# Two hardware queues for the first tiles, 13 warm-up matmuls and both context products at the start

### What does this kernel compute?

```python
def _L0_cond_ref(x, c, weight, c_weight, bias):
    out = lax.conv_general_dilated(x, weight, window_strides=(STRIDE,), padding=[(PAD, PAD)], dimension_numbers=('NCH', 'OIH', 'NCH'), feature_group_count=GROUPS)
    ctx = jnp.einsum('nd,od->no', c, c_weight)
    out = out + ctx[:, :, None] + bias[None, :, None]
    return out
...
base = x @ W_base.T + b_base
return base + lora_out.reshape(x.shape[:-1] + (W_base.shape[0],))
...
x = x + _L0_ffn_ref(_L0_cond_ref(x, cond_128, ...), ...)
x = x + _L1_ffn_ref(_L1_cond_ref(x, ...), ...)
```

### What does the change do?

Four things move. The first two convolution tiles are issued by ScalarE's queue instead of SyncE's, and the small conditioning tile `cond` between them instead of by GpSimd. The number of warm-up matmuls, which multiply zeros into `mix` before anything has landed, goes from 6 to 13. The second half of the context product runs between the convolutions of tiles 0 and 1 instead of in the middle of step 1, and writes the second half of `acc[1]` instead of `mix`; VectorE's part of it moves up with it. ScalarE casts the first operand half ahead of the last convolution tile and the second half ahead of weight piece 0.

```diff
@@ sync @@
             load_band(0)
-            load_conv(0, 0)
             load_band(1)
-            load_conv(0, 1)
             load_conv(1, 0)
             load_conv(1, 1)
@@ gpsimd @@
-            pool.dma_start(cond[:, :], cond_t).then_inc(s_cond, 16)
@@ scalar @@
+            def load_conv(t, e):
+                g0 = e * GROUPS
+                act.dma_start(xc[:, t % 2, g0:g0 + GROUPS, :], x_conv[t, :, g0:g0 + GROUPS, :])\
+                    .then_inc(s_xc[t][e], 16)
...
+            load_conv(0, 0)
+            act.dma_start(cond[:, :], cond_t).then_inc(s_cond, 16)
+            load_conv(0, 1)
             band_high(0)
             split_x(0, 0)
             band_high(1)
             split_x(0, 1)
             split_x(1, 0)
+            high(0, (0,))
             split_x(1, 1)
-            high(0, (0,))
-            split_high(0)
             high(0, (1,))
-            for p in range(1, LAYER_PIECES - 1):
+            for p in range(LAYER_PIECES - 1):
                 split_high(p)
@@ vector @@
-                    out=ctxb[:, own, :], in0=(acc[1], mix)[half][:, 0:NB * CH]...
+                    out=ctxb[:, own, :], in0=acc[1][:, half * HALF:half * HALF + NB * CH]...
...
             input_low(0, (1,))
+            context(1)
             for p in range(1, 7):
                 split_low(p)
...
             expert_low(0)
-            context(1)
             split_x(2, 0)
@@ tensor @@
             def context(half):
-                if half == 0:
-                    pe.wait_ge(s_cond, 16)
-                else:
-                    pe.wait_ge(s_lift, 2 * 2)
+                pe.wait_ge(s_cond, 16)
...
-            warm_up(6)
+            warm_up(13)
             context(0)
             conv(0)
+            context(1)
             conv(1)
...
-            pe.wait_ge(s_ctx, 1)
+            pe.wait_ge(s_ctx, 2)
             first_chunks(1, ((0, 0), (0, 1), (1, 0), (1, 1), (0, 2), (1, 2)))
-            context(1)
             turn(0)
             chunk(1, 2)
             experts(0)
             hidden_mm0()
-            pe.wait_ge(s_ctx, 2)
             conv(2)
```

More of the change, by code:

```diff
@@ L693, in context @@
                 nc.vector.scalar_tensor_tensor(
-                    out=ctxb[:, own, :], in0=(acc[1], mix)[half][:, 0:NB * CH].rearrange("p (b o) -> p b o", b=NB)[:, own, :],
+                    out=ctxb[:, own, :], in0=acc[1][:, half * HALF:half * HALF + NB * CH].rearrange("p (b o) -> p b o", b=NB)[:, own, :],
                     scalar=S_CONV, in1=fsc[:, :].unsqueeze(1).broadcast_to([P, NB // 2, CH]), op0=ALU.mult, op1=ALU.add)\
@@ L868, in context @@
             def context(half):
-                if half == 0:
-                    pe.wait_ge(s_cond, 16)
-                else:
-                    pe.wait_ge(s_lift, 2 * 2)
+                pe.wait_ge(s_cond, 16)
                 for b in range(half * NB // 2, (half + 1) * NB // 2):
-                    m = nc.tensor.matmul((acc[1], mix)[half][:, b * CH:(b + 1) * CH], embt[:, b:b + 1].broadcast_to([CD, P]), cwt,
+                    m = nc.tensor.matmul(acc[1][:, half * HALF + b * CH:half * HALF + (b + 1) * CH], embt[:, b:b + 1].broadcast_to([CD, P]), cwt,
                                          start=True, stop=True)
```

### What did one profiled run look like?

One profiled execution on the slowest core, in us unless ns is written; L12 is line 12 of the kernel. 1 busy time (PEld: TensorE's weight loads), 2 busy tenths in 40 slices (PEclk: granted clock), 3 DMA queues, 4 the chain that ended last, 5 costly groups with the idle time before them and its releaser, 6 DMA issues.

```text
span 146.0 us, 2467 instructions; the slowest of 8 cores (143.2 to 146.0 us)
## 1 busy us (share of the span) xinstructions
PE 134.9 (92%) x983; PEld 78.3 (54%) x983; DVE 88.0 (60%) x178; ACT 50.8 (35%) x84; POOL 20.7 (14%) x35
## 2 busy tenths in 40 slices
PE   6559998869994999999999999999999999999993
PEld 2459643326781346384554645746564656465563
DVE  0326887886408869899679859864625361536021
ACT  3335765762304574433067292120103010301000
POOL 2006889001020022320002000200000000000000
PEclk9999999999999599999999999999999999999999
DMA  3999999999999949899230700070300030003022
GB/s 95 233 272 311 329 316 332 319 326 293 259 350 309 245 151 154 229 283 214 42 139 9 135 0 4 0 126 18 146 2 0 0 144 4 2 0 144 0 76 72
DMA packets 7387, 22.21 MB, mean 152 GB/s; under 512 B 928, under 2 KB 1184, under 8 KB 7376
## 3 DMA queue, kind: packets, MB, share of 16 engines
q1 hardware_dynamic: 6048, 17.65, 37.2%
q0 software_dynamic: 1328, 4.40, 15.9%
HBM read 19.96 MB, written 2.10 MB: 151 GB/s over the span
## 4 chain that ended last, share of the span: by engine, by line
PE 66%; DMA 23%; SPq 5%; ACT 1%; DVE 1%; issue 1%; DVEq 0%
PE acc L789 47%; DMA stage<-w_l_dram 8%; DMA res<-b_l_dram 8%; DMA res<-x_dram 7%; PE acc L814 6%; PE gat L783 6%; PE mix L861 4%; SPq L261 2%; SPq L254 2%; PE mix L844 2%; DVE res L618 1%; SPq L268 1%; ACT w L361 1%; PE mix L913 1%; PE gat L824 1%
## 5 line engine op out<-in xcount | busy, mean ns | idle before, releaser
L789 PE MATMUL acc<-w,ah 128*128 128x512 f16 (+2 forms) x272 | 70.3, 372 | 0.0
L789 PE MATMUL acc<-w,al 128*128 128x512 f16 (+2 forms) x136 | 40.6, 370 | 0.0
L789 PEld LDWEIGHTS acc<-w,ah 128*128 128x128 f16 x272 | 24.7, 99 | 21.8 <-issue 2.1
L499 DVE SCALAR_TENSOR_TENSOR w<-stage,w 128x1160 f16<-128x1160 f32 (+1 forms) x16 | 21.7, 1379 | 2.8 <-ACT w L361 2.7
L361 ACT ACTIVATE w<-stage 128x1160 f16<-128x1160 f32 (+1 forms) x16 | 18.4, 1167 | 5.2 <-DMA stage<-w_l_dram 5.2
L789 PEld LDWEIGHTS acc<-w,al 128*128 128x128 f16 x136 | 12.8, 99 | 13.3 <-issue 0.8
L783 PE MATMUL gat<-w,ah 128*128 128x136 f16 (+1 forms) x128 | 16.5, 223 | 2.5 <-ACT w L361 1.3
L376 ACT ACTIVATE ah<-act 128x512 f16<-128x512 f32 x16 | 9.4, 626 | 25.2 <-DVE act L532 20.6
L783 PEld LDWEIGHTS gat<-w,ah 128*128 128x128 f16 x128 | 10.9, 98 | 9.9 <-ACT w L361 4.4
L844 PE MATMUL mix<-band,xp 128*128 128x128 f16 x192 | 13.4, 238 | 1.5 <-ACT band L441 1.5
L844 PEld LDWEIGHTS mix<-band,xp 128*128 128x128 f16 x192 | 13.0, 109 | 2.0 <-ACT band L441 1.7
(11 more groups left out here) (110 smaller groups left out, 132.1 us busy)
## 6 DMA issues: line engine op xcount, KB each, us to landing
stage<-w_l_dram SPq DMA_DIRECT2D x8, 580.5 KB, 12.6
stage<-w_l_dram SPq DMA_DIRECT2D x8, 580.0 KB, 11.5
res<-b_l_dram POOLq DMA_DIRECT2D x8, 512.0 KB, 9.5
xc<-x_conv_dram SPq DMA_DIRECT2D x8, 258.0 KB, 8.8
res<-x_dram SPq DMA_DIRECT2D x4, 512.0 KB, 18.8
out_dram<-res SPq DMA_DIRECT2D x7, 256.0 KB, 2.1
stage<-lora_b_dram SPq DMA_DIRECT2D x2, 512.0 KB, 6.4
toep<-conv_w_dram SPq DMA_DIRECT2D x2, 256.0 KB, 5.0
```

The source lines that it names most:

```text
L499: return nc.vector.scalar_tensor_tensor(out=dst, in0=full, scalar=scale, in1=high, op0=ALU.mult, op1=ALU.subtract).then_inc(done, 1)
L789: nc.tensor.matmul(sums(n, c0, c1), operand(n, a, k), w[:, k, b, c0:c1], start=(k == 0 and i == 0), stop=False)
```

### What were the times without the change?

| what | before |
|---|---|
| device time, median of 3 runs (lowest to highest) | 147.46 us (147.4 to 147.53) |
| device time of the profiled execution | 148.01 us |
| its span, slowest core (core 7) | 146.0 us |
| spans of the eight cores | 143.2 to 146.0 us |
| busy: TensorE, VectorE, ScalarE | 134.9, 88.0, 50.8 us |
| the chain that ended last: TensorE, DMA, SyncE's queue | 66%, 23%, 5% of the span |
| core 7: the first split of conditioning weights (`toep`) begins, first issue | 4.14, 0.81 us |
| core 7: the second half of the band is written by ScalarE | 8.86 to 9.49 us |
| core 7: convolution starts, halts, goes on | 7.43, 8.06, 9.54 us |
| core 7: first weight piece starts to be split | 14.28 us |
| core 7: first product with weights | 16.45 us |

### What was expected?

Before 47 us the slowest core was taken as bound by residual and bias transfers, afterwards by gapless TensorE. An earlier bias landing gave 147.46 - 0.5 = about 147.0 us, range 145.9 to 148.0 us.

### Did it help?

New time over old: 1.0172, so slower.

The changed kernel takes 150.2 us (median of 4 runs, from 149.64 up), the kernel before beside it 147.43 us (146.8 to 147.53). The ratio is 1.0172, with a 95% interval of 1.0119 to 1.0225: it is slower. One of its four runs, at 166.12 us, had a whole die at a granted clock of 0.83; it and the run of 150.38 us, and such disturbed or overlong runs of the other kernels, are left out of the ratios, so that this one rests on two runs of the changed kernel.

A forecast was written before the change was run, and what follows sets the result against it.

The forecast's parts named there:

- what the end hangs on: Before 47 us the slowest core waits for residual tile (10.06 us) and bias (11.73 us) to land, until 44.4 us.
- the bytes stay the same, so a second queue can win only 0.2 to 0.6 us at the start, and the landing moves by this: DMA engines are full from 7.4 to 47 us, so the bias lands only 0.2 to 0.6 us sooner.
- The second queue's win at the start: In the first 7.4 us, where DMA engines idle 2.4 us, a second queue wins 0.2 to 0.6 us.
- Leave TensorE warm: Seven more warm-ups at 0.46 us each end near 7.2 us, when the convolution could start, and cost little.
- The clock loss of 1.7 us after the wait: After TensorE's 1.90 us gap, granted clock 0.78 over 7.8 us loses 1.7 us, and likeliest stays.
- The stated way to a slower time: Longer gap lowers the clock for another 1 us, landing unchanged: 148.4 us; chance of slower by over 0.2% was 0.24.

The follow-up runs named there:

- the kernel with the band halves first: The changed kernel with the second band half first in ScalarE's queue and the first convolution tile second in SyncE's; ratio 1.0045, 149.96 us.

### Why was the prediction wrong?

It forecast 147.0 us (145.9 to 148.0), a little faster, and the kernel takes 150.2 us, 1.7% slower.

**The main cause is ScalarE's new order of casts, once the loads are moved.** ScalarE writes the high parts of the weight pieces, and a staging buffer takes its next piece only after that. The change casts the first weight piece behind the second half of the first operand, which waits for the end of the first convolution. With the two queues the second half of the convolution's weights (the band) lands later, the convolution ends later, so the casts of the weight pieces start later (17.17 us instead of 14.28 on the slowest cores), staging buffers come free later, and SyncE, which issues in program order, sends the first residual tile at 24.96 instead of 22.29 us. With nothing but ScalarE's order put back, the changed kernel ran at 0.9999 and 0.9989 of the kernel before in two sessions, each of runs side by side on one chip; unchanged it ran at 1.0068 and 1.0146 beside them. Loads and order alone, in the kernel before, gave 1.0122; the loads alone 0.9982; and warm-ups, context product and order without the loads 1.0012. So neither half alone cost anything measurable. That it takes both is less firm than that the order is the cause: the two halves ran in another session, in which the whole change was not run and the nearest kernel with both (the changed kernel with 6 warm-ups) lost only 0.5% (0.9999 to 1.0093). The mean span of the eight cores there points the same way: 146.14 us with both, against 145.66 before, 145.58 without the loads and 145.52 with the loads alone. The old order put back two things, piece 0 ahead of the second operand half and the last convolution tile ahead of the first; that the first of them is what costs is read from the timelines and was not run apart.

**What was right: what the end hangs on.** The prediction said that before 47 us the slowest core waits for the bias to land on the first residual tile, and that work won on TensorE ahead of that wait is only waited away. In all 88 core traces of the eleven profiles the span is the start of the first residual addition plus 101.5 to 102.8 us (146.0 - 44.47 = 101.5 before, 147.9 - 45.67 = 102.2 after). TensorE's idle time before its product that follows the wait did grow, from 1.90 to 3.73 us.

**The step that failed: "the bytes stay the same, so a second queue can win only 0.2 to 0.6 us at the start, and the landing moves by this".** It took the DMA engines as full to 47 us whatever happens. They are full only while staging buffers come free, and they had less to do from 16.4 to 32.0 us: 0.83 busy at 250 GB/s on the slowest core after, against 0.98 at 322 GB/s before. ScalarE's reordering stood in the diff and was no term of the sum. The tile was issued 2.67 us later on the slowest core, its two transfers took 1.47 us less, and the addition moved by +1.20 us instead of by -0.5. On the mean of the eight cores of these two executions the tile was issued 1.57 us later and the addition did not move (43.03 against 43.10 us): in this pair the loss is in the latest core. Over the runs of the two later sessions the mean span grew too, by 0.44 and 1.19 us. In the changed kernel's execution the core that issued the tile first (20.72 us) also added first (40.01 us), and the one that issued it last (24.96 us) added last (45.67 us). The rest of the 1.9 us by which the span grew is 0.7 us behind the addition (102.2 against 101.5), where the granted clock was 0.60 instead of 0.78.

**The second queue's win at the start did not come.** The prediction gave it 0.2 to 0.6 us. It did not bring the band sooner. The first band half was cast at 4.59 instead of 4.14 us and the second at 10.31 instead of 8.86 us, on the means of the cores 9.46 instead of 7.54 us. Between 4 and 6 us the slowest core's DMA moved 132 GB/s against 246 GB/s before, as the windows of after and before show (stretch, us, PE busy, PEclk, DMA share, GB/s), first after:

```profile
0.00:7.40 7.40, 6.14 (x25) 1.00 0.66 172
4.00:6.00 2.00, 2.00 (x7) 1.00 0.76 132
```

and before:

```profile
4.00:6.00 2.00, 0.34 (x3) 1.00 0.97 246
```

Over the whole 7.4 us the bytes were nearly the same, 172 against 166 GB/s on these cores and 164 against 160 on the mean of all. At the 300 GB/s of the next stretch this is a gain of about 0.1 us, by estimate. What changed is which tile had them.

The Trainium skill, "DMA: Bandwidth & Descriptors", section "Issuing engines are not separate DMA queues", says that transfers started by different engines run on the same 16 DMA engines and interleave, and that only issue time is saved. The trace agrees: the SyncE transfer of the second band half was issued 0.6 us earlier and took 8.8 us instead of 6.7. Why the engines moved less in those 2 us, after more in the first 4, no run shows.

**The warm-ups were priced about right.** Thirteen end at 6.38 us (7.2 was forecast, at the 0.46 us each of the first six) and the context product behind them takes 1.00 instead of 1.97 us. "Leave TensorE warm" held for four products of the convolution (0.39 us instead of 0.63): the halt of 3.55 us that followed ended with the low clock again, 0.62 over 7.4 to 16.4 us. That halt came from the late band half and was not foreseen.

**The clock loss of 1.7 us after the wait cost the kernel before nothing.** The prediction took 1.7 us as lost to a granted clock of 0.78 over the 7.8 us after the wait. Core 7 with a granted clock of 0.78 after the wait and core 0 with 1.00 both have 101.5 us from the addition to the end, because at full clock TensorE idles there for VectorE, whose tile the next gate product needs. That product starts 7.00 us after the addition on both. The timelines before show it, first core 0, then core 7 (start us, us, instructions, idle before and what ended it):

```profile
51.07 0.33 PE L824 MATMUL gat<-ident,hw 128*128 128x128 f32 x1 [1.58 <-DVE hw L548]
```

```profile
51.47 0.33 PE L824 MATMUL gat<-ident,hw 128*128 128x128 f32 x1
```

The stated way to a slower time, a longer gap with a lower clock, was real, 0.7 us here instead of its 1 us, but not the main cause. In all profiles the eight cores with a granted clock of 0.68 or less from 47.2 to 55.0 us have 102.2 to 102.8 us behind the addition, and the other 80 have 101.5 to 101.8.

### What carries over to other kernels?

Where casts free the buffers of a load queue, the order of the caster is part of the load schedule: put a cast whose data has landed ahead of one that waits for another engine, and price every reordering in a diff by what waits behind it in that queue. A DMA that is full before a change stays full only as long as its buffers come free, so follow the chain of releases and not the bytes alone. Moving first transfers to a second queue changes which one lands last; check the latest tile that the first work needs, not the earliest.

### What did the runs show of the hardware that was not expected?

- A lower clock of TensorE after the wait mostly cost nothing: of 42 core traces with a granted clock under 0.95 from 47.2 to 55.0 us, 34, with 0.78 to 0.94, end as if it had been full (at most 101.8 us behind the addition). On the one compared above, TensorE used up idle time that a core at full clock had.
- Two hardware queues at the start moved more bytes than one with GpSimd's beside it in the first 4 us, fewer in the next 2, and in 7.4 us as many: 142, 152 and 164 against 107, 236 and 160 GB/s on the means of the cores. In the kernel with the band halves first a tile of 68 KB, second in ScalarE's queue, took until 9.31 us to land.
- The time is the latest of eight cores whose spans scatter: 141.7 to 147.9 us in one execution of the kernel after. Its mean span, 144.7 us, was the same as that of the kernel before in the two first profiles, while the slowest core was 1.9 us longer.
- The kernel before took 147.43 to 149.37 us in the median from session to session, as much as the effect itself; only runs beside each other could tell it.
